# Value-output projection as three float32r products of split operands, with the rising decay applied to the queries

## The edit

`wvo` is split once into `wvo_hi` and `wvo_lo` (ScalarE, VectorE), and TensorE waits for both before its first sequence. The rising decay moves from `z` to the queries: the sigmoid writes `q_sig`, and VectorE multiplies it by `rise` into `qT`. `z` is read from PSUM into a float32r high part (ScalarE) and a low part (VectorE), and the projection is three float32r products in place of one float32 product. `norm_stats` of a later sequence moves from the head of VectorE's loop to its end.

```diff
 # ScalarE
-                nc.scalar.activation(qT[b % 2][:], ps_q[:], ACT.Sigmoid, bias=bq_c).then_inc(q_ready, 1)
+                nc.scalar.activation(q_sig[b % 2][:], ps_q[:], ACT.Sigmoid, bias=bq_c).then_inc(q_sig_ready, 1)
+            def high_z(b):
+                act.wait_ge(z_psum_ready, b + 1)
+                nc.scalar.copy(z_hi[:], ps_z[:]).then_inc(z_hi_ready, 1)
...
             high_ffn(0)
             high_ffn(1)
+            act.wait_ge(wvo_ready, 1)
+            nc.scalar.copy(wvo_hi[:], wvo[:]).then_inc(wvo_hi_ready, 1)
             copy_xT(0)
...
                 if b + 1 < B:
                     sigmoid_k(b + 1)
+                high_z(b)
 # VectorE
-            def scale_z(b):
-                dve.wait_ge(z_psum_ready, b + 1)
-                nc.vector.tensor_tensor(z[:], ps_z[:], rise, ALU.mult).then_inc(z_ready, 1)
+            def decayed_q(b):
+                dve.wait_ge(q_sig_ready, b + 1)
+                nc.vector.tensor_tensor(qT[b % 2][:], q_sig[b % 2][:], rise, ALU.mult).then_inc(q_ready, 1)
+            def low_z(b):
+                dve.wait_ge(z_hi_ready, b + 1)
+                nc.vector.tensor_tensor(z_lo[:], ps_z[:], z_hi[:].bitcast(F32), ALU.subtract).then_inc(z_lo_ready, 1)
...
             norm_apply(1)
+            dve.wait_ge(wvo_hi_ready, 1)
+            nc.vector.tensor_tensor(wvo_lo[:], wvo[:], wvo_hi[:].bitcast(F32), ALU.subtract).then_inc(wvo_lo_ready, 1)
             dve.wait_ge(decay_loaded, 16)
+            decayed_q(0)
+            norm_stats(2)
             for b in range(B):
-                if b + 2 < B:
-                    norm_stats(b + 2)
                 silu(b, 0)
...
                 if b + 2 < B:
                     norm_aggregate(b + 2)
+                if b + 1 < B:
+                    decayed_q(b + 1)
+                if b + 3 < B:
+                    norm_stats(b + 3)
                 if b == B - 1:
                     low_h(b, 2)
-                scale_z(b)
+                low_z(b)
 # TensorE
                 def project(b, parts):
-                    pe.wait_ge(z_ready, b + 1)
+                    pe.wait_ge(z_hi_ready, b + 1)
                     for bank, cols in parts:
-                        nc.tensor.matmul(bank[:, cols], wvo[:], z[:, cols], start=False, stop=True).then_inc(out_psum_ready, 1)
+                        nc.tensor.matmul(bank[:, cols], wvo_lo[:], z_hi[:, cols], start=False, stop=False)
+                        nc.tensor.matmul(bank[:, cols], wvo_hi[:], z_hi[:, cols], start=False, stop=False)
+                        pe.wait_ge(z_lo_ready, b + 1)
+                        nc.tensor.matmul(bank[:, cols], wvo_hi[:], z_lo[:, cols], start=False, stop=True).then_inc(out_psum_ready, 1)
...
-            pe.wait_ge(wvo_ready, 1)
+            pe.wait_ge(wvo_hi_ready, 1)
+            pe.wait_ge(wvo_lo_ready, 1)
             pe.wait_ge(has_lo_ready, 1)
```

More of the change, by code:

```diff
@@ L52, in build @@
         wvo = sb("wvo", [P, P])
+        wvo_hi = sb("wvo_hi", [P, P], F32R)
+        wvo_lo = sb("wvo_lo", [P, P], F32R)
         ffn_int = sb("ffn_int", [P, 3, HID], I32)
@@ L73, in build @@
         xT_lo = sb2("xT_lo", [P, T], F32R)
+        q_sig = sb2("q_sig", [P, T])
         qT = sb2("qT", [P, T])
@@ L79, in build @@
         state = sb("state", [P, LB - 1, P])
-        z = sb("z", [P, T])
+        z_hi = sb("z_hi", [P, T], F32R)
+        z_lo = sb("z_lo", [P, T], F32R)
         sig_g = sb("sig_g", [P, NH, T])
@@ L112, in build @@
         wvo_ready = sem("wvo_ready")
+        wvo_hi_ready = sem("wvo_hi_ready")
+        wvo_lo_ready = sem("wvo_lo_ready")
         qk_hi_ready = sem("qk_hi_ready")
@@ L131, in build @@
         k_psum_ready = sem("k_psum_ready")
+        q_sig_ready = sem("q_sig_ready")
         q_ready = sem("q_ready")
@@ L141, in build @@
         z_psum_ready = sem("z_psum_ready")
-        z_ready = sem("z_ready")
+        z_hi_ready = sem("z_hi_ready")
+        z_lo_ready = sem("z_lo_ready")
         gate_psum_ready = sem("gate_psum_ready")
```

## The computation

```python
xn = layernorm(x)                                   # x: (8, 512, 128)
# attention, 4 blocks of 128 tokens, DECAY = 0.99
v = xn @ Wv * (1 - DECAY); k = sigmoid(xn @ Wk + bk); q = sigmoid(xn @ Wq + bq)
a = einsum('bntd,bnsd->bnts', q, k) * decays        # lower triangle of DECAY**(i-j)
y = einsum('bnts,bnsv->bntv', a, v)
kv_blk = einsum('bntd,bntv->bndv', k, v * decays[-1, :, None])
kv = einsum('nm,bmdv->bndv', block_decays, shifted(kv_blk))
attn = (y + einsum('bntd,bndv->bntv', q, kv) * decays[:, :1]) @ Wo
# feed-forward, integer weights of -127..127 scaled by 1/127, hidden size 384
ffn = (silu(xn @ wg.T) * (xn @ wu.T)) @ wd.T
out = x + attn + ffn
```

## The kernel as it stood

| what | value |
|---|---|
| time, median of 3 runs | 104.61 us (102.41 to 105.11) |
| the profiled execution's own time | 103.79 us |
| its span | 102.0 us |
| TensorE matmul busy | 93.1 us (91%) |
| VectorE busy | 68.0 us (67%) |
| ScalarE busy | 54.2 us (53%) |
| GpSimd busy | 57.6 us (56%) |
| share of TensorE in the chain that ended last | 82% |
| longest wait of TensorE (for `n_beyond`, up to 9.58 us) | 2.9 us |
| mean granted TensorE clock | 0.983 |

### One profiled run, no edit

One profiled execution on the slowest core, in us unless ns is written; L12 is line 12 of the kernel. 1 busy time (PEld: TensorE's weight loads), 2 busy tenths in 40 slices (PEclk: granted clock), 3 DMA queues, 4 the chain that ended last, 5 costly groups with the idle time before them and its releaser, 6 DMA issues.

```text
span 102.0 us, 1587 instructions
## 1 busy us (share of the span) xinstructions
PE 93.1 (91%) x534; PEld 76.1 (75%) x534; DVE 68.0 (67%) x164; ACT 54.2 (53%) x111; POOL 57.6 (56%) x93
## 2 busy tenths in 40 slices
PE   4862979999999999999999999999999999999970
PEld 4751638987699869986898689868987898778740
DVE  0329789965888497929792979297935793488750
ACT  1513355757376737672777268536754575547300
POOL 3040060549964996499648964896589757605400
PEclk9999759999999999999999999999999999999999
DMA  1982146000062005300440045002200140002003
GB/s 52 247 337 80 53 182 206 0 10 0 0 232 76 0 0 172 146 0 0 161 148 3 0 116 193 6 0 100 106 0 0 50 156 6 0 6 100 0 6 103
DMA packets 4617, 7.79 MB, mean 76 GB/s; under 512 B 512, under 2 KB 1664, under 8 KB 4608
## 3 DMA queue, kind: packets, MB, share of 16 engines
q1 hardware_dynamic: 4176, 6.88, 19.9%
q10 hardware_dynamic: 432, 0.79, 2.3%
HBM read 5.57 MB, written 2.10 MB: 75 GB/s over the span
## 4 chain that ended last, share of the span: by engine, by line
PE 82%; DMA 6%; DVE 4%; issue 3%; ACT 1%; SPq 1%
PE ps_a L486 7%; PE ps_o L469 7%; PE ps_z L498 6%; DMA ffn_int<-in_ffn_w 6%; PE ps_o L448 6%; PE ps_o L451 5%; PE ps_a L495 5%; PE ps_z L513 5%; PE ps_t L430 4%; PE ps_g L448 4%; PE ps_g L451 3%; PE ps_u L448 3%; PE ps_u L451 3%; PE ps_t L483 3%; PE ps_q L435 2%
## 5 line engine op out<-in xcount | busy, mean ns | idle before, releaser
L221 POOL TENSOR_TENSOR h_lo<-h,h_hi 128x512 fp32r<-128x512 f32 x22 | 28.4, 1291 | 15.0 <-ACT h_hi L268 14.9
L268 ACT CAST h_hi<-h 128x512 fp32r<-128x512 f32 x24 | 14.7, 614 | 1.1 <-DVE h L350 1.1
L360 DVE TENSOR_TENSOR z<-ps_z,decay_c 128x512 f32<-128x512 f32 x8 | 5.5, 690 | 13.6 <-PE ps_z L513 13.6
L264 ACT ACTIVATE sig_g<-ps_g 128x512 f32<-128x512 f32 x16 | 9.6, 599 | 7.2 <-PE ps_g L451 7.2
L344 DVE SCALAR_TENSOR_TENSOR silu_g<-ps_g,sig_g 128x512 f32<-128x512 f32 x16 | 11.0, 686 | 3.1 <-ACT sig_g L264 3.1
L264 ACT ACTIVATE sig_g<-ps_q 128x512 f32<-128x512 f32 x8 | 4.8, 598 | 12.4 <-PE ps_q L451 12.4
L448 PE MATMUL ps_o<-h_lo,ffn_hi 128*128 128x512 f32 (+1 forms) x24 | 11.2, 465 | 0.1
L350 DVE SCALAR_TENSOR_TENSOR h<-ps_u,silu_g 128x512 f32<-128x512 f32 x16 | 11.0, 686 | 0.3
L216 POOL TENSOR_SCALAR xn<-xt,minus_mean,rstd 128x128 f32<-128x128 f32 x24 | 10.5, 453 | 1.0 <-issue 1.0
L256 ACT ACTIVATE qT<-ps_q,qk_f 128x512 f32<-128x512 f32 x8 | 5.5, 689 | 9.3 <-PE ps_q L438 9.3
L321 DVE BATCH_NORM_STATS2 stats<-xt 128x6 f32<-128x128 f32 x32 | 7.0, 279 | 4.6 <-DMA xt<-in_x_tok 4.6
(11 more groups left out here) (85 smaller groups left out, 216.6 us busy)
## 6 DMA issues: line engine op xcount, KB each, us to landing
xf<-in_x_feat SPq DMA_DIRECT2D x8, 256.0 KB, 3.0
xt<-in_x_tok SPq DMA_DIRECT2D x7, 256.0 KB, 2.7
out_y<-y_out SPq DMA_DIRECT2D x7, 256.0 KB, 2.0
ffn_int<-in_ffn_w SPq DMA_DIRECT2D x3, 192.0 KB, 6.1
decay_c<-in_decay ACTq DMA_DIRECT2D x1, 512.5 KB, 6.2
xt<-in_x_tok SPq DMA_DIRECT2D x2, 128.0 KB, 3.1
out_y<-y_out SPq DMA_DIRECT2D x2, 128.0 KB, 2.2
qk_f<-in_qk_w ACTq DMA_DIRECT2D x1, 129.0 KB, 2.9
```

The costliest lines, as they stand in the source:

```text
L221: nc.gpsimd.tensor_tensor(h_lo[:, c], h[:, c], h_hi[:, c].bitcast(F32), ALU.subtract).then_inc(h_lo_ready[c], 1)
L264: nc.scalar.activation(sig_g[:, c], gate_bank[c][:], ACT.Sigmoid, scale=SCALE).then_inc(sig_g_ready, 1)
L268: nc.scalar.copy(h_hi[:, c], h[:, c]).then_inc(h_hi_ready, 1)
```

## Measured

New time over old: 1.060, so slower.

The changed kernel takes 109.19 us (median of 4 runs, 108.46 to 109.9), beside 104.86 us before (4 runs). The ratio is 1.060, 95% interval 1.051 to 1.068: slower. The profiled execution took 108.46 us (span 106.6), beside 103.79 (span 102.0).

What follows compares the result with a forecast made beforehand. TensorE was taken to bound the kernel. The terms -1.3 - 0.2 + 1.9 gave +0.4 us on 104.61; with a possible 1.5 us for the clock, the likeliest time was put at 105.2 us, range 103.0 to 107.2.

Steps and rivals of the forecast that it cites:

- Three float32r products cost less than one float32 product (0.16 us per sequence): Projection in each sequence: 0.70 us instead of 0.86, so 0.16 us less per sequence, 1.3 us over eight.
- "TensorE is busy without a gap", and VectorE's extra operation has room: Every sequence: TensorE never pauses; VectorE and ScalarE each gain about one 128x512 operation, the shifted ones ready before their readers.
- The late low half costs 1.9 us at the start: Start-up: TensorE waits for wvo_lo instead of ffn_lo; first gate matmul moves from 15.29 to about 17.2 us, 1.9 later.
- The granted clock falls a second time, worth 1.5 us, with two chances in five: Pause before the first sequence, about 2.5 us: clock may fall to 0.50 again, about 1.5 us more, two chances in five.
- likeliest case: Whole kernel: likeliest time 105.2 us; chance of staying within 2% 0.66.
- The last sequence gives back 0.2 us: Last sequence: may give back another 0.2 us, since only the projection's third product waits for VectorE's low half.

## Review

### Why the prediction was wrong

The forecast was 105.2 us with a range of 103.0 to 107.2, no change by the 2% measure; the kernel took 109.19 us. The main cause of the slowdown is one small operation in the start-up. VectorE computes the low half of the projection weight behind the normalisation of sequence 1, TensorE waits for it before its first sequence, and the pause also halves its clock. With that operation alone moved ahead of the statistics of sequence 1, the kernel took 105.47 us instead of 109.19. The forecast had priced both costs, but counted the clock only as a chance. What it had wrong was the steady state: with the clock in full its own terms (1.3 and 0.2 us off, 1.9 and 1.5 on, from 104.61) give 106.5 us, still inside its range, and the gain of 1.3 us that turned into a loss of 0.6 carried the kernel out of it.

- **Three float32r products cost less than one float32 product (0.16 us per sequence): right.** The distance across the projection fell from 1.33 to 1.16 us. The 1.3 us forecast over eight sequences never showed in the total, because of the next point.
- **"TensorE is busy without a gap", and VectorE's extra operation has room: this step failed.** Once per sequence TensorE already stood 0.23 us for GpSimd's third low part of `h`, and the new operation lengthens that. `decayed_q` reads two SBUF tensors and runs against GpSimd's subtractions. It began at 59.26 while GpSimd was at one until 59.65, and took 0.94 us instead of 0.69. The next low part, begun at 59.81, then took 1.55 us instead of 1.29. TensorE's wait rose to 0.48 us, 0.25 more against 0.16 saved (over seven sequences 3.3 us of waiting instead of 1.6). The period went from 10.51 to 10.59 us, a loss of 0.57 us over seven where 1.1 were forecast as a gain. With one of its inputs taken from PSUM (which leaves the sigmoid out of the result), the same operation in the same place took 0.69 us and the period was 10.36.
 By the rule in the Trainium skill, page "SBUF — State Buffer", section "Who interferes with whom", a VectorE instruction with two SBUF inputs contends with a GpSimd instruction that reads SBUF, and the later one waits for the other to end. The traces agree in size, but not to the end of the other operation, as both ends come 0.13 to 0.14 us early: 59.65 plus the usual 0.69 is 60.34, near the end at 60.20, and 60.20 plus 1.29 is 61.49, near the end at 61.36.
- **The late low half costs 1.9 us at the start: right.** It was 1.99 us, counted from the end of the split of the feed-forward weights (`ffn_lo`), for which TensorE had waited before.
- **The granted clock falls a second time, worth 1.5 us, with two chances in five: it fell, and the size was right.** After 2.75 us without a matmul the rows show 0.50 (1.2 GHz) from about 18.1 to 21.5 us; from the first gate matmul to the first attention product it took 4.01 us instead of 2.45, so 1.56 us were lost. With eight unneeded matmuls in the pause and the wait left in place, that distance was 2.45 us again and the kernel took 107.16 us. In all four runs of the changed kernel the mean granted clock was 0.936 to 0.968; with the low half moved ahead it was 0.976 to 0.984 in eight of ten. The kernel before had shown it once: a wait of 2.9 us, then 0.50. The sum left the cost out of its likeliest case.
 The Trainium skill, page "TensorE: Matmul & The Clock Gate", section "The HAM clock gate (the "warmup" mystery)", has the same two levels and says that the throttled one is the default and that activity releases it; the filled pause agrees.
- **The last sequence gives back 0.2 us: wrong, a small term.** From the last attention product to the end it took 10.73 us against 10.69. The high half on ScalarE (0.59 us in the chain) and the low half on VectorE (0.70 us) now stand one behind the other after `z`, where one scaling of 0.70 us stood. The products behind them did get shorter, from 1.45 to 1.05 us up to the last residual addition, but in all it took 2.37 us from `z` to there instead of 2.14.

The sum with measured terms is 2.0 (wait) + 1.6 (clock) + 0.6 (seven periods) + 0.0 (end) = 4.2 us, beside a measured difference of 4.3 us between the medians. The two profiled spans differ by 4.6 us; the other 0.44 us were there before the split feed-forward weights were done, and their cause stays open.

### What to carry to other kernels

Before TensorE's first long run of work, list what it waits for, and put whatever makes the last of it into an idle stretch upstream; here a 0.29 us subtraction in the wrong place cost 3.7 us. Some 1.6 us of that were the slow clock after a pause of 2.75 us, so price such a pause with it; unneeded matmuls bought that part back. Before moving an elementwise operation, look where its inputs live and what GpSimd does at that moment: a short wait of the bounding engine for GpSimd in the profile before can be the place where a gain is lost, as here.

### What the runs showed of the hardware

- A 128x512 VectorE multiplication took 0.69 us with no GpSimd work beside it (first sequence of the changed kernel) or with one input in PSUM, and a median of 0.92 us over the eight with two SBUF inputs, seven of them near GpSimd's subtractions. The loss fell on both engines, about 0.25 us each.
- A float32 matmul of 512 columns cost 0.86 us in place and a float32r one 0.23, so a split product in three parts is only about a fifth cheaper (0.70).
- The granted clock fell after pauses of TensorE of 2.75 and 2.77 us ahead of the first sequence, and in all six profiles after the start-up's wait for `n_beyond` (2.71 to 3.75 us). It stayed at 1.00 after pauses of 1.54, 1.34 and 0.86 us. Each is a single profiled execution.
- The fall does not come at a fixed distance: it lay 2.1 us behind the end of the pause in the kernel before, 0.4 us behind it in the changed kernel's second pause, and 0.1 us ahead of it with the low half moved early.
